# Bias lines on SyncE's queue, maxima products in 32-row groups, and new orders in a two-layer attention and FFN kernel on eight cores

## The diff under test

- The bias lines are stored by SyncE and no longer by ScalarE, behind the expert weights' load (`le`) and ahead of `lk1`; the loads of the FFN weights (`lp`, `lf`) come behind both tables (`bm`, `bt`).
- The maxima's keys (`kb16`) hold two heads for each feature row, not all eight of a block; each group of 32 rows goes to a bank of its own. 16 products of 128 columns replace 4 of 512, and the bias is added after them by 8 products of 256 columns, not 4 of 512.
- The row sums of the FFN weights become five pieces (`sp`, `sf0` to `sf3`), their rounding four (`tf`, `tg`, `tw`, `tx` on ScalarE too) and the exponentials two of two banks each (`a`, `b`).
- All orders, banks and filling products are new: 25 filling products become 17.

```diff
-FILL = {
-    ("ka0", 0): 2, ("bl", 0): 5, ("m0", 0): 2, ("m0", 1): 3, ("sa", 0): 3, ("g0", 0): 1, ("f1", 0): 4,
-    ("w1", 0): 1, ("x3", 0): 3, ("o1", 1): 1,
-}
+FILL = {("sa", 0): 7, ("x0", 0): 1, ("t0", 0): 2, ("q0", 1): 2, ("w0", 1): 2, ("x2", 1): 1, ("r1", 1): 1, ("sr", 0): 1}


 PROGRAMS = {
     "sp": """
-        ls/0 lx/0 lq0/0 lx/1 lc/0 lk0/0 le/0 bm/0 lp/0 lf/0 bt/0 lv0/0 lb/0 lk1/0 lr/0 tf/0 lv1/0 tw/0 tx/0 tg/0
-        tu/0 ya/0 yb/0 ya/1 yb/1
+        lx/0 lc/0 ls/0 lk0/0 lq0/0 lx/1 le/0 bl/0 lk1/0 bm/0 lv0/0 bt/0 lr/0 lb/0 lp/0 lf/0 lv1/0 tf/0 tg/0 tu/0
+        tw/0 tx/0 ya/0 yb/0 ya/1 yb/1
     """,
     "pool": """
-        n0a/0 n0a/1 kb0/0 n1a/0 n1a/1 kb1/0 e0/0 e1/0 e0/1 e1/1 n2a/0 n2b/0 n2b/1 n2a/1 ub/0 n3a/0 n3a/1 c2/0
-        c1/0 c3/0 c0/0 c0/1 c2/1 c1/1 ya/0 yb/0
+        n0a/0 n0a/1 kb0/0 n1a/0 n1a/1 e0/0 kb1/0 e1/0 e0/1 e1/1 n2b/0 n2a/0 n2a/1 ub/0 n2b/1 n3a/0 n3a/1 c2/0
+        c0/0 c1/0 c3/0 c0/1 c2/1 c1/1 yb/0 ya/0
     """,
     "act": """
-        bl/0 x0/0 x0/1 k0/0 q0/0 es/0 et/0 t0/0 q0/1 z0/0 st/0 t0/1 w0/0 z0/1 d0/0 v0/0 we0/0 w0/1 we1/0 v0/1
-        we2/0 d0/1 tf/0 x1/0 tw/0 we3/0 g/0 x1/1 e1/0 e0/0 g/1 h/0 e1/1 h/1 e0/1 x2/0 q1/0 x2/1 q1/1 t1/0 z1/0
-        t1/1 z1/1 w1/0 v1/0 w1/1 d1/0 d1/1 v1/1 x3/0 l/0 x3/1 c2/0 c1/0 l/1 c3/0 c0/0 c0/1 c2/1 c1/1 c3/1
+        x0/0 bl/0 q0/0 x0/1 es/0 k0/0 q0/1 t0/0 z0a/0 z0b/0 et/0 w0/0 t0/1 d0/0 v0/0 we0/0 we1/0 we2/0 z0b/1
+        z0a/1 w0/1 we3/0 x1/0 d0/1 v0/1 sf0/0 g/0 sf1/0 e0/0 x1/1 h/0 e1/0 g/1 sf2/0 sf3/0 e0/1 sp/0 e1/1 h/1
+        tg/0 tf/0 tx/0 x2/0 tw/0 q1/0 x2/1 q1/1 t1/0 z1a/0 z1b/0 t1/1 z1a/1 z1b/1 v1/0 w1/0 w1/1 d1/0 d1/1 v1/1
+        x3/0 l/0 x3/1 c2/0 c0/0 l/1 c1/0 c3/0 c0/1 c2/1 c1/1 c3/1
     """,
     "dve": """
-        n0a/0 bl/0 n0a/1 k0/0 sa/0 n0b/0 n0b/1 ka0/0 q0/0 m0/0 a0/0 q0/1 m0/1 g0/0 va0/0 d0/0 f0/0 st/0 r0/0
-        we0/0 d0/1 o0/0 n1a/0 r0/1 n1b/0 we1/0 x1/0 o0/1 a1/0 n1a/1 n1b/1 g/0 x1/1 ka1/0 g/1 we2/0 tw/0 we3/0
-        tf/0 tx/0 b/0 e2/0 e3/0 n2a/0 b/1 e2/1 n2b/0 e3/1 n2a/1 va1/0 n2b/1 g1/0 m1/0 tg/0 m1/1 f1/0 d1/0 d1/1
-        r1/0 r1/1 o1/0 n3a/0 o1/1 n3b/0 n3a/1 x3/0 n3b/1 l/0 x3/1 sr/0 c2/0 l/1 c1/0 c3/0 c0/0 c0/1 c1/1 c2/1
+        n0a/0 k0/0 sa/0 n0b/0 n0a/1 ka0/0 n0b/1 q0/0 bl/0 m0/0 q0/1 ka1/0 m0/1 a0/0 va0/0 d0/0 g0/0 f0/0 r0/0
+        we0/0 we1/0 o0/0 n1a/0 n1b/0 d0/1 x1/0 r0/1 g/0 o0/1 n1a/1 n1b/1 we2/0 x1/1 we3/0 g/1 b/0 e2/0 sf/0 sp/0
+        e3/0 n2a/0 b/1 e2/1 a1/0 n2b/0 e3/1 n2a/1 n2b/1 g1/0 m1/0 va1/0 m1/1 f1/0 tf/0 tg/0 tx/0 tw/0 d1/0 d1/1
+        r1/0 r1/1 o1/0 n3a/0 o1/1 n3b/0 n3a/1 x3/0 n3b/1 l/0 x3/1 sr/0 c2/0 l/1 c0/0 c1/0 c3/0 c0/1 c2/1 c1/1
         c3/1 yb/0 ya/0 ya/1 yb/1
     """,
     "pe": """
-        bl/0 sa/0 ka0/0 x0/0 x0/1 q0/0 m0/0 q0/1 t0/0 s0/0 z0/0 m0/1 g0/0 w0/0 s0/1 t0/1 va0/0 z0/1 d0/0 f0/0
-        v0/0 w0/1 r0/0 v0/1 d0/1 o0/0 ka1/0 r0/1 x1/0 o0/1 eb0/0 ea1/0 g/0 ea0/0 x1/1 eb1/0 h/0 g/1 ea0/1 eb0/1
-        ea1/1 eb1/1 h/1 eb2/0 b/0 ea2/0 ea3/0 eb3/0 eb2/1 b/1 ea2/1 ea3/1 eb3/1 g1/0 x2/0 va1/0 q1/0 x2/1 m1/0
-        q1/1 s1/0 t1/0 m1/1 z1/0 f1/0 t1/1 s1/1 z1/1 v1/0 w1/0 w1/1 d1/0 v1/1 d1/1 r1/0 r1/1 o1/0 o1/1 sr/0 x3/0
-        l/0 x3/1 c2/0 c1/0 l/1 c3/0 c0/0 c0/1 c2/1 c1/1 c3/1 pb/0 pa/0 yb/0 ya/0 pa/1 ya/1 pb/1 yb/1
+        sa/0 bl/0 x0/0 ka0/0 q0/0 x0/1 m0/0 q0/1 t0/0 s0/0 z0/0 ka1/0 m0/1 w0/0 va0/0 t0/1 d0/0 g0/0 v0/0 f0/0
+        r0/0 s0/1 z0/1 o0/0 w0/1 d0/1 x1/0 v0/1 r0/1 g/0 ea0/0 o0/1 eb1/0 eb0/0 ea1/0 x1/1 h/0 eb2/0 eb0/1 b/0
+        g/1 ea0/1 ea2/0 ea1/1 ea3/0 eb1/1 eb3/0 h/1 ea2/1 b/1 eb2/1 ea3/1 eb3/1 x2/0 q1/0 g1/0 x2/1 m1/0 q1/1
+        va1/0 t1/0 m1/1 s1/0 z1/0 f1/0 t1/1 s1/1 z1/1 v1/0 w1/0 w1/1 d1/0 v1/1 d1/1 r1/0 r1/1 o1/0 o1/1 x3/0
+        sr/0 l/0 x3/1 c2/0 c0/0 l/1 c1/0 c3/0 c0/1 c2/1 c1/1 c3/1 pa/0 pb/0 yb/0 pa/1 ya/0 ya/1 pb/1 yb/1
     """,
 }
...
+        kb16 = [sb(f"kb16{l}", [P, KT, S, 2], BF16) for l in range(2)]
...
+            def lines_out(c):
+
+                sp.wait_ge(*emptied("bl", c))
+                sp.dma_start(ld16.rearrange("(a p) h -> p a h", p=JL), lines16[:]).then_inc(lines_stored, 16)
+                for half in range(2):
+                    sp.dma_start(ld32[half].rearrange("(a p) n -> p a n", p=JL), lines32[:, :, half]).then_inc(lines_stored, 16)
...
-                    if l == 1:
-                        pool.wait_ge(*emptied("m0", CH - 1, I * KT - 1))
-
-                    for m in range(KT):
-                        pool.tensor_tensor(kbh[l][:, m], bc(kraw[l][:, m], 2, 2 * PJ), bc(c_s["hmask"], 1, S),
-                                           ALU.mult).then_inc(kbh_ready[l], 1)
+                    pool.tensor_tensor(kb16[l][:], bc(kraw[l][:], 3, 2), bc(bc(c_s["smask"], 1, S), 1, KT),
+                                       ALU.mult).then_inc(kb16_ready[l], 1)
...
-            def line_store(c):
+            def line_copy(c):

                 act.wait_ge(*filled("bl", c))
                 act.activation(lines32[:], psum("bl", c)[0:JL, 0:2 * H].rearrange("p (a n h) -> p a h n", a=2, h=2),
                                ACT.Copy).then_inc(lines32_ready, 1)
-                act.wait_ge(lines16_ready, 1)
-                act.dma_start(ld16.rearrange("(a p) h -> p a h", p=JL), lines16[:]).then_inc(lines_stored, 16)
-                act.wait_ge(lines32_ready, 1)
-                act.sem_inc(freed[HOMES["bl", c][0]], 1)
-                for half in range(2):
-                    act.dma_start(ld32[half].rearrange("(a p) n -> p a n", p=JL), lines32[:, :, half]).then_inc(lines_stored, 16)
...
-            def probabilities(l):
-                def piece(c):
-                    for r in range(PJ):
+            def probabilities(l, part):
+                def piece(c):
+                    for r in (2 * part, 2 * part + 1):
...
+            def row_sums_in(j):
+                def piece(c):
+                    act.wait_ge(ld_fc, 16)
+                    for m in (2 * j, 2 * j + 1):
+                        act.activation(tfn[:, m], wfc_s[:, m], ACT.Abs, accum_out=sfc[:, m:m + 1]).then_inc(fc_sums, 1)
+                return piece
+
+            def rounded_in(half):
+
+                def piece(c):
+                    act.wait_ge(zeroed, 2)
+                    act.wait_ge(fc_inverses, 1)
+                    for m in half_of(tfn, half):
+                        act.activation(wfc_s[:, m], wfc_s[:, m], ACT.Identity, scale=sfcr[:, m:m + 1],
+                                       bias=magic[:]).then_inc(fc_rounded[half], 1)
+                return piece
+
...
-                dve.tensor_copy(lines16[:], psum("bl", c)[0:JL, 0:2 * H].rearrange("p (a h) -> p a h", a=2)).then_inc(lines16_ready, 1)
+                dve.tensor_copy(lines16[:], psum("bl", c)[0:JL, 0:2 * H].rearrange("p (a h) -> p a h", a=2)).then_inc(emptied("bl", c)[0], 1)
...
             def maxima(l):
                 def piece(c):
                     dve.wait_ge(zeroed, 2)
-                    for i in range(I):
-                        for m in range(KT):
-                            k = i * KT + m
-                            dve.wait_ge(*filled(f"m{l}", c, k))
-                            dst = mx[l][:, first_tile(c) + i].rearrange("p (r c) -> p r c", r=PJ)[:, :, 2 * m:2 * m + 2]
-                            src = psum(f"m{l}", c, k)[:].rearrange("p (s r h) -> p r h s", r=PJ, h=2)
-                            dve.tensor_reduce(dst, src, X, ALU.max).then_inc(emptied(f"m{l}", c, k)[0], 1)
+                    for r in range(PJ):
+                        dve.wait_ge(*filled(f"m{l}", c, r))
+                        dst = mx[l][:, tiles(c), 32 * r:32 * r + 2 * KT].rearrange("p i (m h) -> p i m h", m=KT)
+                        src = psum(f"m{l}", c, r)[:].rearrange("p (i m s h) -> p i m h s", i=I, m=KT, h=2)
+                        dve.tensor_reduce(dst, src, X, ALU.max).then_inc(emptied(f"m{l}", c, r)[0], 1)
...
             def max_scores(l):

                 def piece(c):
-                    free(f"m{l}", c)
+                    for r in range(PJ):
+                        free(f"m{l}", c, r)
                     if c == 0:
-                        pe.wait_ge(kbh_ready[l], KT)
+                        pe.wait_ge(kb16_ready[l], 1)
                     if l == 0:
                         pe.wait_ge(*emptied("q0", c))
                     else:
                         pe.wait_ge(q16_ready[l], c + 1)
+                    for ii in range(I):
+                        i = first_tile(c) + ii
+                        for m in range(KT):
+                            at = (ii * KT + m) * P
+                            ends = ii == I - 1 and m == KT - 1 and not biased(l, c)
+                            for r in range(PJ):
+                                rows = slice(32 * r, 32 * r + 32)
+                                last = pe.matmul(psum(f"m{l}", c, r)[:, at:at + P], q16[l][rows, m, i * P:(i + 1) * P],
+                                                 kb16[l][rows, m].rearrange("p s h -> p (s h)"), start=ii == 0 and m == 0,
```

(93 more changed lines are left out.)

## The program it belongs to

```python
# x (8, 512, 256), ctx (8, 64, 256); 16 heads of 16 features; a core has one row of the batch
x = x + L0_xattn(layernorm(x), ctx)      # scores = q k^T + bias[bucket(mem - tok)], softmax over 64 keys, @ wo
x = x + L0_ffn(layernorm(x))             # 8 experts of 256x256, top 1 by the router, times its gate
x = x + L1_xattn(layernorm(x), ctx)      # scores / 4, with biases on Q, K, V and the output
x = x + L1_ffn(layernorm(x))             # both weights rounded to -1, 0, 1 by row:

scale = clip(mean(abs(w), axis=1, keepdims=True), 1e-05, None)
tern  = clip(round(w / scale), -1, 1)
h = bitlinear(x, w_fc) + gate * (x @ v.T @ fast_b.T @ u.T)
y = bitlinear(relu(h) ** 2, w_proj)
```

## The kernel as it stood

| what | value |
|---|---|
| time, median of 3 runs | 138.73 us (138.23 to 143.9) |
| the profiled execution's time, and its span | 139.62 us, 137.8 us |
| spans of the eight cores | 130.7 to 137.8 us |
| mean granted clock of the profiled core | 0.950 |
| PE, DVE, ACT, POOL busy | 109.7, 82.1, 66.0, 44.1 us |
| PE, DVE, ACT busy in 20 to 40 us | 12.15, 5.62, 11.20 us |
| the same in 40 to 60 us | 17.51, 14.25, 16.65 us |
| the same in 60 to 80 us | 16.47, 19.01, 7.59 us |
| the same in 80 to 100 us | 17.43, 16.36, 6.95 us |
| the same in 100 to 120 us | 17.43, 9.50, 7.98 us |
| chain that ended last, by engine | PE 31%, DVE 21%, DMA 21%, ACT 16% |

### Profiler output for the unedited kernel

How to read it: one execution, slowest core, us unless ns; L and a number is a source line. 1 busy time by engine, 2 the same in 40 slices (tenths; PEclk the granted TensorE clock), 3 DMA queues, 4 the chain that set the end, 5 groups by cost and what they waited for, 6 DMA issues and landing times.

```text
span 137.8 us, 2170 instructions; the slowest of 8 cores (130.7 to 137.8 us)
## 1 busy us (share of the span) xinstructions
PE 109.7 (80%) x751; PEld 69.1 (50%) x751; DVE 82.1 (60%) x203; ACT 66.0 (48%) x147; POOL 44.1 (32%) x65
## 2 busy tenths in 40 slices
PE   6758969570498976999793899889697976999990
PEld 1328726230484665454341345554443845887880
DVE  0329056250006797789999978887804785357782
ACT  3000497464708999777540000255676012599800
POOL 8512600000000010108999631500083030278530
PEclk9999999998569999999999779999999997799999
DMA  3999407999910000000002960004403000000004
GB/s 101 190 298 296 148 0 119 362 296 178 276 59 2 5 0 0 0 0 0 0 0 47 219 120 0 0 5 60 21 0 76 5 0 0 0 0 0 5 0 152
DMA packets 9070, 10.47 MB, mean 76 GB/s; under 512 B 6428, under 2 KB 7364, under 8 KB 8676
## 3 DMA queue, kind: packets, MB, share of 16 engines
q1 hardware_dynamic: 8148, 10.07, 30.0%
q10 hardware_dynamic: 912, 0.26, 0.9%
HBM read 8.48 MB, written 0.55 MB: 65 GB/s over the span
## 4 chain that ended last, share of the span: by engine, by line
PE 31%; DVE 21%; DMA 21%; ACT 16%; issue 4%; SPq 3%; POOL 2%; ACTq 1%; DVEq 0%; POOLq 0%
PE ps L1057 11%; DMA bst<-bias_lines 10%; DMA bias_lines<-lines 8%; PE ps L1189 4%; ACT prob L588 3%; PE ps L1374 3%; DMA x<-x 3%; PE ps L1375 3%; ACT wfc_s L669 3%; DVE tpn L983 2%; DVE x L931 2%; ACT prob L689 2%; PE ps L1114 2%; DVE ewl L811 2%; ACT ewh L616 2%
## 5 line engine op out<-in xcount | busy, mean ns | idle before, releaser
L453 POOL TENSOR_TENSOR rstd<-ve,neghalf 128x2 f32<-128x2 f32 x8 | 5.6, 694 | 57.2 <-DVE ve L830 57.2
L1057 PE MATMUL ps<-ewh,xh 128*128 128x512 f16 x32 | 12.6, 395 | 4.2 <-DVEq L924 2.7
L556 ACT ACTIVATE xT<-ps 128x512 f32<-128x512 f32 x4 | 2.4, 597 | 24.6 <-PE ps L1114 24.6
L1057 PE MATMUL ps<-ewh,xl 128*128 128x512 f16 x32 | 12.7, 396 | 0.0
L862 DVE TENSOR_REDUCE mx<-ps 128x8 bf16<-128x512 f32 x16 | 9.9, 684 | 4.6 <-PE ps L1057 4.6
L1057 PE MATMUL ps<-ewl,xh 128*128 128x512 f16 x32 | 12.6, 395 | 0.0
L520 POOL TENSOR_TENSOR ew_s<-prob 128x512 f32<-128x512 f32 x7 | 8.5, 1213 | 7.1 <-ACT prob L689 7.0
L1053 PE MATMUL ps<-zeros 128*128 128x512 bf16 x25 | 9.2, 479 | 1.3 <-POOL zeros L436 1.3
L1014 DVE TENSOR_TENSOR rl<-ew_s,rh 128x512 f16<-128x512 f32 x8 | 7.0, 897 | 5.2 <-POOL ew_s L520 5.1
L1189 PE MATMUL ps<-bst,con_s 128*128 128x160 f32 x16 | 5.0, 480 | 6.1 <-DMA bst<-bias_lines 6.1
L588 ACT ACTIVATE prob<-ps 128x512 f32<-128x512 f32 x16 | 8.3, 604 | 3.3 <-PE ps L1202 3.3
(11 more groups left out here) (185 smaller groups left out, 273.7 us busy)
## 6 DMA issues: line engine op xcount, KB each, us to landing
ew_s<-ew SPq DMA_DIRECT2D x1, 2048.0 KB, 13.6
wp_s<-wp SPq DMA_DIRECT2D x1, 1024.0 KB, 9.2
wfc_s<-wfc SPq DMA_DIRECT2D x1, 1024.0 KB, 13.3
wvo_s<-wvo SPq DMA_DIRECT2D x2, 512.0 KB, 10.3
bst<-bias_lines SPq DMA_DIRECT2D x2, 320.0 KB, 14.1
x<-x SPq DMA_DIRECT2D x2, 256.0 KB, 5.2
wkq_s<-wkq SPq DMA_DIRECT2D x1, 512.0 KB, 16.5
out<-x SPq DMA_DIRECT2D x4, 128.0 KB, 1.8
```

The source lines that it names most:

```text
L1057: last = pe.matmul(dst, lhsT, rhs, start=n == 0, stop=n == len(terms) - 1)
```

## Timing with the edit

The kernel now needs 7.1% less time.

The changed kernel took 128.69 us, the median of 4 runs (128.27 to 128.82), beside 138.75 us for the kernel before on the same chip; the ratio is 0.9286, with a 95% interval of 0.9236 to 0.9336. The spans of the cores went from 130.7 to 137.8 us to 121.7 to 127.0 us.

What follows compares the result with a forecast made beforehand. The prediction saw the core waiting on the position bias early, on VectorE and ScalarE later. From 138.7 us it took 5.5 (table), 2.5 (middle) and 0.5 (32-row groups, keys), gave back 2.5: 132.7 us, between 127.5 and 138.0.

Steps and rivals of the forecast that it cites:

- faster as the likely case: Whole kernel: faster by over 2% with chance 0.74, within 2% with 0.16, slower with 0.10.
- The table ahead of the FFN weights: Token table loaded before 2 MB of FFN weights, so TensorE's bias products start earlier: 5.5 us of a 6.1 us wait.
- The wait of 6.1 us: TensorE's wait for the token table before the change, the table being queued behind 2 MB of FFN weights.
- a table near 31 us: Lines copied at about 16 us and stored at about 19 let the token table land near 31 us, not 36.4.
- The middle: Around the expert products: rounding and three ternary pieces moved off, 8.0 us in all, of which 2.5 us counted.
- ScalarE's rounding: Rounding of the FFN weights, 2.90 us of the chain, moves to where ScalarE is idler; part of the 8.0 us.
- The giving back: Ternary block before the second layer's inverses, row sums among the routing, fewer filling products: 2.5 us lost together.
- The only price that the prediction has for the ternary pieces: Three ternary pieces of VectorE, 1.68, 1.75 and 1.67 us, moved to where they now stand as one block.
- The row sums: Row sums now standing among the routing, one part of the 2.5 us given back, with no size of its own.
- The 0.5 us for the 32-row groups: Products in 32-row groups and the shorter key preparation together give 0.5 us.
- the fewer filling products: Fewer filling products, one part of the 2.5 us given back, with no size of its own.

## Afterwards

### Why the prediction was right

**The result.** 132.7 us was forecast, with a range of 127.5 to 138.0 and faster as the likely case; it became 128.69 us. Direction and range held; the gain was mis-sized, 6.0 us against 10.1.

**The main cause.** The gain lies in two stretches. From the first bias product to the first expert product the median core needs 13.0 us and not 19.1. The first chunk's softmax, values and inverses and the expert scales are done before the bias products, so its output product follows directly on them: it starts 5.1 us after the first bias product and not 11.1 us, as when it stood behind the second chunk's softmax. From its start to the first expert product it took 8.0 us and takes 7.9. With TensorE's order alone put back the stretch took 21.0 us, the first expert product came 4.9 us later, and the kernel took 133.35 us, in a single execution. Among the expert products 28.0 us became 25.5 on the median core, as three ternary pieces left VectorE: with all four moved in the kernel before, and nothing else but the loads that wait for them, it went from 137.33 to 133.90 us.

**The table ahead of the FFN weights, 5.5 us by an earlier start of the bias products: this step failed as it was put.** The wait of 6.1 us did vanish, but the bias products start at 34.6 us on the median core, where they started at 34.0, since TensorE arrives later, with the first chunk's work done. What the wait held was turned into work, and the gain appears behind the bias products. The first expert product came 5.7 us earlier (47.6 against 53.3 us); that this is close to the 5.5 is luck, as it is another term. The queue's order is still needed: with the FFN weights back ahead of the table the bias products started 3.3 us later and the kernel took 132.38 us. With both put back it took 139.49 and 141.11 us, slower than the kernel before, so the two are worth more together than the sum of each. The forecast of a table near 31 us was right: with the bias products taken early they started at 31.2 us.

**The middle, 2.5 us of the 8.0 us taken off VectorE and ScalarE: right in size on the median core, and for VectorE's part right in its reason.** The expert stretch went from 28.0 to 25.5 us, and it stopped there because TensorE is busy all of it (25.50 of 25.50 us); VectorE's pieces alone gave 2.9 us. ScalarE's rounding, 2.90 of the 8.0 us, did not lie in this stretch: in the kernel before it stood between the output product and the first expert product, which took 8.0 us with it and take 7.9 without.

**The giving back, 2.5 us: the term that was most mis-sized.** It had no breakdown. The only price that the prediction has for the ternary pieces is that among the expert products, about 1.7 us each. In the block behind the second layer's maxima the four take about 3.0 us together (0.69 to 0.91 us each), in time in which VectorE waited; the stretch that holds the block went from 15.4 to 14.9 us. The row sums show no cost among the routing; put early, with the FFN weights back ahead of the table, they left the kernel at 131.79 us (0.963 of the kernel before), where it had 132.38 us (0.954) without that. Without this term the sum is 130.2 us.

**The last 1.5 us.** The time is that of the slowest core, and the median core gained less. On the slowest core of the kernel before the expert stretch took 29.6 us at a granted clock of 0.94, and 25.5 us at 1.00 on every core of the changed kernel: 4.1 us and not 2.5. This difference of 1.6 us is about what is missing, but it rests on one profiled execution of each. The 0.5 us for the 32-row groups was not isolated, and neither were the fewer filling products; the maxima of the second chunk begin their bias part later than before, 25.6 against 24.2 us.

**What stays open.** The 6.1 us were not built up from the kernel before. With the table early there, the first chunk's work early and its output product directly behind the bias products, the stretch stayed at 19.0 us and the kernel at 139.13 us. Its trace shows two reasons: half of the output product waited for a bank that the second chunk's exponentials read (about 2 us), and the transposes of the layernorm still stood behind the second chunk's values and inverses in TensorE's order (about 3 us). In the changed kernel the transposes come first, the exponentials are two pieces, and the one that frees the shared bank comes first; that these two suffice is argued from the timelines, not run.

### What to carry to other kernels

A wait for a transfer is worth what can be done in it, and that shows behind the wait, not at its end: look for what the next engines do once it is over, and move that in front. Such a move pays only when the whole chain behind the wait follows it, banks included: with the first pieces moved and the rest of the chain left in its old order, the kernel was no faster than before (136.73 and 139.13 us). When a partial build gains nothing, look in its trace for the next piece that is ready and not yet issued. And take the price of a piece from the place where it will stand, since the neighbour engines change it.

### What the runs showed of the hardware

The same ternary piece, 1,024 elements in each of 128 partitions, took 1.75 us among the expert products and 0.68 us at 93.62 us in the same kernel, the one before. The timeline of the kernel before, core 7, for VectorE and for GpSimd:

```profile
68.18 1.76 DVE L983 TENSOR_SCALAR tpn<-wp_s 128x1024 bf16<-128x1024 int16 x1
...
93.62 0.68 DVE L983 TENSOR_SCALAR tfn<-wfc_s 128x1024 bf16<-128x1024 int16 x1
```

```profile
65.77 1.27 POOL L482 TENSOR_TENSOR x<-x,att 128x512 f32<-128x512 f32 x1
67.11 2.28 POOL L482 TENSOR_TENSOR x<-x,xT 128x512 f32<-128x512 f32 x1
```

GpSimd's addition beside it, begun at 67.11, took 2.28 us against 1.27 for the same one before. Both engines' instructions are longer here, where they overlap, so moving the pieces out relieved VectorE by 5.3 us and charged it 2.3 us at the new place. The Trainium skill, page "SBUF — State Buffer", section "Who interferes with whom", says that VectorE and GpSimd share one pair of ports, that a `tensor_scalar` in a two-port mode, or an instruction with two inputs in SBUF beside a GpSimd instruction that reads SBUF, contends with GpSimd, and that the later of the two is blocked. The trace agrees in that both were lengthened (1.76 against 0.68 us, 2.28 against 1.27 us).

The granted clock fell in the changed kernel where TensorE had gaps: two of 2.1 and 1.8 us lie between 21 and 27.4 us on core 2, and the mean granted clock is 0.94 from 20 to 25 us, 0.50 (the lower level, 1.2 GHz) from 25 to 30 us and 0.88 from 30 to 35 us. There the products for the sums (L1245 x16) took 1.94 us, against 1.07 us at 2.4 GHz in the kernel before. The mean granted clock of the cores is 0.929 to 0.970, against 0.950 to 0.987 before.

In the expert stretch it is the other way round. In the kernel before, TensorE had gaps there (24.46 of 28.00 us busy on core 6), and on two of eight cores the clock fell: to 0.77 from 75 to 80 us on core 7, where TensorE had been busy 3.70 of the 5 us before, and to 0.79 in the same 5 us on core 1, where it had been busy 2.31 of the 5 us before, at 0.87. Core 0 had the same 2.31 us and kept 1.00. The two cores took 29.6 and 29.4 us for the stretch and the others 28.0 to 28.1. In the changed kernel TensorE has no gap there, and all eight cores kept 1.00.
